# A feed-forward's residual addition moves to VectorE, straight from PSUM

## The edit

The down product's PSUM bank is read by VectorE, which adds it to X in place. ScalarE's copy, GpSimd's addition, the buffer `o_sb` and the semaphore `o_out` are gone. TensorE's next down product waits for `added` where it waited for `o_out`. On VectorE the addition stands behind `ve_turn` of the next tile and ahead of `qi.ve_power`; at the end, both last additions stand behind the last `ve_turn`.

```diff
-        o_sb = sb("o_sb", [P, 2, D])
...
         def pe_down(pe, t):
             if not known_below(t, 1):
-                pe.wait_ge(o_out, t)
+                pe.wait_ge(added, t)
...
-        def act_result(act, t, par):
-            act.wait_ge(down_done, t + 1)
-            if not known_below(t, 2):
-                act.wait_ge(added, t - 1)
-            act.activation(o_sb[:, par], o_ps, ACT.Copy).then_inc(o_out, 1)
-
-        def pool_add(pool, t, par):
-            pool.wait_ge(o_out, t + 1)
+        def ve_result(ve, t):
+            ve.wait_ge(down_done, t + 1)
             x = tile_of(e.X, t)
-            pool.tensor_tensor(x, x, o_sb[:, par], ALU.add).then_inc(added, 1)
+            ve.tensor_tensor(x, o_ps, x, ALU.add).then_inc(added, 1)
...
                 qi.act_magic(act, tile(0), least)
-                if tile(-2) is not None:
-                    act_result(act, tile(-2), par)
...
                 if tile(-1) is not None:
                     ve_turn(ve, tile(-1))
+                if tile(-2) is not None:
+                    ve_result(ve, tile(-2))
                 qi.ve_power(ve, tile(0))
...
-                if tile(-2) is not None:
-                    pool_add(pool, tile(-2), par)
                 pool_restore_i(pool, qi_tile, par)
...
                 ve_turn(ve, BATCHES - 1)
+                ve_result(ve, BATCHES - 2)
+                ve_result(ve, BATCHES - 1)
...
-                pool_add(pool, BATCHES - 2, 0)
-                pool_add(pool, BATCHES - 1, 1)
...
                 act_turn(act, BATCHES - 1)
-                act_result(act, BATCHES - 2, 0)
-                act_result(act, BATCHES - 1, 1)
```

More of the change, by code:

```diff
@@ L1979, in phase_ffn @@
         up_done, silu_done, inner_done = sem("up_done"), sem("silu_done"), sem("inner_done")
-        i_turned, i_hid, i_lod, down_done, o_out, added, stored = (
-            sem(n) for n in ("i_turned", "i_hid", "i_lod", "down_done", "o_out", "added", "stored"))
+        i_turned, i_hid, i_lod, down_done, added, stored = (
+            sem(n) for n in ("i_turned", "i_hid", "i_lod", "down_done", "added", "stored"))
         def tile_of(x, t):
```

## The computation

```python
def _mx_linear(x2d, w):
    return _mx_dequant(x2d) @ _mx_dequant(w).T
...
gate = _mx_linear(x2d, gate_w)
up = _mx_linear(x2d, up_w)
h = jax.nn.silu(gate) * up
out = _mx_linear(h, down_w)
...
x = x + _L1_ffn_ref(_layernorm(x, axis=-1), L1_ffn_gate_w, L1_ffn_up_w, L1_ffn_down_w)
```

## Where the time went without the edit

| what | us |
|---|---|
| median of 3 executions | 1727.82 |
| lowest, highest | 1723.0, 1729.22 |
| the profiled execution | 1727.22 |
| its span | 1725.4 |
| PE busy | 1545.4 (90%) |
| DVE (VectorE) busy | 875.0 (51%) |
| ACT (ScalarE) busy | 649.4 (38%) |
| POOL (GpSimd) busy | 648.1 (38%) |

### One profiled run, no edit

The page is one execution under the profiler, slowest core; times in us unless marked ns, Lnnn a source line. Parts: engine busy times, 40 slices in busy tenths (PEclk is TensorE's granted clock), DMA queues, the critical chain, the costliest instruction groups (busy, mean ns, idle before and its releaser), DMA issues. The chain is left out here.

```text
span 1725.4 us, 25959 instructions
## 1 busy us (share of the span) xinstructions
PE 1545.4 (90%) x9584; PEld 1331.9 (77%) x9584; DVE 875.0 (51%) x1670; ACT 649.4 (38%) x1885; POOL 648.1 (38%) x519
## 2 busy tenths in 40 slices
PE   2569999999999948999999999978899999758887
PEld 2469999989999947777777777765799999647676
DVE  6543343433446765333333333446666667557875
ACT  0334444434444432222222222215455555434442
POOL 4114331331335530263543627222444444124544
PEclk8779999999999967999999999988999999979999
DMA  5020110010000010000010100032000000000000
GB/s 201 1 103 1 74 49 2 2 44 6 1 1 1 1 54 1 0 29 26 12 43 0 53 0 0 0 106 68 1 2 1 1 0 1 1 1 10 12 10 19
DMA packets 13899, 40.43 MB, mean 23 GB/s; under 512 B 1648, under 2 KB 8112, under 8 KB 12144
## 3 DMA queue, kind: packets, MB, share of 16 engines
q1 hardware_dynamic: 12960, 36.43, 6.2%
q10 hardware_dynamic: 848, 2.76, 0.4%
HBM read 37.09 MB, written 2.10 MB: 23 GB/s over the span
## 5 line engine op out<-in xcount | busy, mean ns | idle before, releaser
L1034 POOL TENSOR_TENSOR in_lo<-inner,in_hi 128x512 fp32r<-128x512 f32 x100 | 128.4, 1284 | 299.6 <-ACT in_hi L993 299.5
L1017 DVE TENSOR_TENSOR gated<-m_bank,silu 128x512 f32<-128x512 f32 x100 | 69.1, 691 | 280.4 <-PE m_bank L795 279.1
L988 ACT ACTIVATE silu<-m_bank 128x512 f32<-128x512 f32 x100 | 59.7, 598 | 354.0 <-PE m_bank L795 354.0
L601 POOL TENSOR_TENSOR b_prob<-b_prob,b_rec 128x512 f32<-128x512 f32 x64 | 66.7, 1042 | 306.3 <-DVE b_rec L570 306.3
L793 PE MATMUL m_bank<-m_hT_hi,m_hi 128*128 128x512 f32 x400 | 157.8, 395 | 0.5 <-ACT silu L988 0.5
L794 PE MATMUL m_bank<-m_hT_lo,m_hi 128*128 128x512 f32 x400 | 157.3, 393 | 0.0
L795 PE MATMUL m_bank<-m_hT_hi,m_lo 128*128 128x512 f32 x400 | 157.0, 392 | 0.0
L515 ACT ACTIVATE b_prob<-b_prob,b_nmax 128x128 f32<-128x128 f32 x256 | 99.3, 389 | 86.5 <-DVE b_nmax L564 86.5
L1567 ACT ACTIVATE t_prob<-t_bank,t_nmax 128x128 f32<-128x128 f32 x256 | 90.5, 369 | 91.1 <-DVE t_nmax L1641 91.1
L793 PE MATMUL m_bank<-m_hi,in_hi 128*128 128x256 f32 x400 | 122.1, 305 | 0.2 <-POOL in_lo L1034 0.2
L795 PE MATMUL m_bank<-m_hi,in_lo 128*128 128x256 f32 x400 | 111.6, 279 | 0.0
(11 more groups left out here) (310 smaller groups left out, 4463.5 us busy)
## 6 DMA issues: line engine op xcount, KB each, us to landing
m_raw<-in_w_moe SPq DMA_DIRECT2D x20, 448.0 KB, 3.5
w_raw<-in_w_attn SPq DMA_DIRECT2D x6, 1024.0 KB, 5.1
fw_raw<-in_w_ffn SPq DMA_DIRECT2D x1, 3072.0 KB, 10.1
fw_raw<-in_w_moe SPq DMA_DIRECT2D x5, 448.0 KB, 9.1
X<-in_x SPq DMA_DIRECT2D x4, 512.0 KB, 13.4
fw_raw<-in_ctxT ACTq DMA_DIRECT2D x1, 2048.0 KB, 12.2
a_ctxn<-in_ctx SPq DMA_DIRECT2D x1, 2048.0 KB, 19.2
w_raw<-in_w_attn SPq DMA_DIRECT2D x1, 2048.0 KB, 17.2
```

The lines of the kernel that those rows point to most:

```text
L601: pool.tensor_tensor(prob[:, h], prob[:, h], over_groups(rec[:, j % 2, h]), ALU.mult).then_inc(norm_done, 1)
L988: act.activation(silu[:, i % 2], g_ps[i % 2][:], ACT.Silu).then_inc(silu_done, 1)
L1017: ve.tensor_tensor(gated[:, par], u_ps[par][:], silu[:, par], ALU.mult).then_inc(gated_done, 1)
L1034: pool.tensor_tensor(in_lo[:, i % RING], inner[:, i % 2], in_hi[:, i % RING].bitcast(F32), ALU.subtract).then_inc(in_lod, 1)
```

## On the chip

Run time went up by 0.51%.

| | before | after |
|---|---|---|
| median of 12 executions, us | 1726.79 | 1735.13 |
| lowest, highest, us | 1722.63, 1729.98 | 1730.48, 1740.08 |
| span of the profiled execution, us | 1725.4 | 1733.6 |

The ratio is 1.0051, with a 95% interval of 1.0038 to 1.0065: the kernel is slower by about 8 us, where 4.5 us were forecast.

What follows compares the result with a forecast made beforehand. VectorE was taken to bound the steady feed-forward: about 12 steady tiles at 0.35 us give 4.2 us, the other two and the tail 0.3 us, so 1727.8 + 4.5 = 1732.3 us, between 1724 and 1738.

Steps and rivals of the forecast that it cites:

- VectorE sets the pace, and an operation put on it costs 0.35 us a tile: Steady feed-forward tiles: VectorE has no gap but two waits, so the added operation lengthens the loop by 0.35 us a tile.
- The addition does not wait for its matmuls: VectorE between lines 2093 and 1922: the addition's matmuls end before the transposes line 2093 waits for, so no wait.
- ScalarE's copy and GpSimd's addition are off the loop, so that taking them away gives nothing: Steady tiles: removing the copy (0.27 us delay to silu) and GpSimd's 0.7 us addition is mostly off the loop.
- The end is a trade that uses up its gain, 0.3 us in all with the last tiles: Kernel's end: one operation replaces two, but the last down projection waits longer; other two tiles and tail add 0.3 us.
- The slow case, a later mask that makes each tile pay 0.7 us: Line 1922's later mask delays ScalarE's magic and silu until the product waits; 14 tiles pay 0.7 us each: 1737.6 us.

## Afterwards

### Why the prediction was right in its direction and short in its size

**The main cause.** The kernel is 8.3 us slower by the medians (1726.79 to 1735.13 us, ratio 1.0051, 1.0038 to 1.0065), where 4.5 us were forecast. In the profiled executions two things make up the change's part. First, about 4 us: VectorE runs the feed-forward's tiles in a loop without a gap but for two waits, and the new addition stands in the gapless stretch. Ten steady tiles went from 116.76 to 120.06 us, 0.33 us each. With the addition moved a few lines up, into the 1.88 us in which VectorE waits for the transposes, the ten tiles took 116.76 us again. Second, 3.4 us in the profiled execution: behind the last tile's maximum the kernel took 23.28 us where it took 19.88 us, because TensorE ran the last eight transposes (1.97 us against 1.03 us) and the last 24 matmuls (5.5 us against 3.0 us) at a granted clock of 0.50. With TensorE's idle gaps of the end filled with matmuls into an unused bank, all of them ran at 1.00 and the end took 20.00 us, against 19.70 us for the kernel before with its gaps filled. The remaining 0.9 us of the profiles' difference lies ahead of the feed-forward's first maximum, in code that is the same, and is within what that code varies by from one profile to the next (8.2 us over eight).

**The number.** The forecast gave a chance of 0.86 to a change within 0.5% and 0.10 to a larger loss; the measured 0.51% lies on that line, with an interval on both sides of it. The forecast time, 1732.3 us, is 2.8 us short and not 3.8 us only because it started from 1727.8 us, the median of three executions, where twelve give 1726.79 us: that is luck.

**VectorE sets the pace, and an operation put on it costs 0.35 us a tile: right.** The addition cost 0.33 us a tile, the time from its start to the next operation's. The record is 0.41 us long, but the records of neighbours overlap. From the first to the last tile this gave +3.9 us (174.93 to 178.86 us), where 4.2 us were forecast for the steady part.

**The addition does not wait for its matmuls: right.** No idle time stands in front of it in the steady tiles.

**ScalarE's copy and GpSimd's addition are off the loop, so that taking them away gives nothing: right.** ScalarE's wait for VectorE grew from 1.47 to 1.80 us as the copy went. With the addition in VectorE's gap and the copy gone, the steady tile is what it was.

**The end is a trade that uses up its gain, 0.3 us in all with the last tiles: the trade right, the term mis-sized.** The last down product did wait longer behind the transposes (2.34 us instead of 1.50 us, +0.84), and the single addition did save 0.77 us behind the last matmul (3.50 to 2.73 us). With the gaps filled in both kernels, and so the clock held up, the ends differ by 0.30 us, the size of the forecast's term. What the forecast did not ask was at which clock TensorE would run the end. The end grew by 3.4 us in the profiled execution, more than ten times the term. The sign stood in the trace of the kernel before: a gap of 4.06 us on TensorE ahead of the last but one down product, and matmuls of 0.41 us among those of 0.28 us behind it. They were hidden only because GpSimd was still busy with the last tile until 0.3 us before the transposes behind them started. The change let this product start earlier and finish well ahead of GpSimd, so TensorE sat idle for 3.16 us there, and the clock was low for what followed.

**The slow case, a later mask that makes each tile pay 0.7 us: not what happened.** Its time, 1737.6 us, is near the measured one by chance, but every steady tile paid 0.33 us once. The later mask on VectorE did not push anything on ScalarE into the loop.

**What stays open.** How many executions end at the lower clock. With tile 13 alone moved to VectorE, and with one of the new kernel's gaps filled, the slow stretch fell on the last but one down product, though that product comes behind the same idle time of 2.34 us as in the kernel after, where it ran at the full clock. The Trainium skill says in "TensorE: Matmul & The Clock Gate", in its part on the clock gate, that the hardware judges TensorE's activity on a timer that runs on its own and is not reset by a kernel, so that the place of a change differs from run to run. No run here shows the timer, but the traces agree that the place differs: of six profiles with idle gaps in the end, three have the slow stretch in the last transposes and matmuls (ends of 21.71, 23.28 and 23.50 us) and three in the down product ahead of them (19.88, 20.04 and 21.15 us); in the two with filled gaps there is none. The times fit a loss in many executions: 1.0051 as changed, 1.0016 (1.0001 to 1.0031) with the gaps filled. The whole kernel's mean granted clock, averaged over 12 executions, points the same way: 0.9493 as changed and 0.9520 with the gaps filled, though these were measured in different sets. But with only the last three tiles moved to VectorE the ratio is 1.0007 (0.9991 to 1.0023), and with tile 13 alone 0.9997 (0.9985 to 1.001), which doesn't exclude that the mean loss is small. The 3.4 us are shown for the profiled execution, not for the median.

### What to carry to other kernels

When work moves to the engine that sets the pace, its price is its start-to-start time and its place: 0.33 us a tile in the gapless stretch, nothing in a wait of the same engine whose inputs are ready. Before a removed operation is booked as free, look at what it was holding back; here its removal let TensorE finish early and go idle ahead of the work that ends the kernel. In the end of a kernel, read the granted clock of TensorE stretch by stretch and compare the lengths of equal matmuls, before and after: a slow stretch that hides behind another engine can come out.

### What the runs showed of the hardware

An idle TensorE is not harmless when it is off the path: in the kernel after the change, 60 useless matmuls (18, 24 and 18) in its gaps took the end from 23.28 to 20.00 us. Eight transposes slow down with the clock as matmuls do, 1.97 us at 0.50 against 1.03 us at 1.00. And two kernels whose TensorE program is the same up to that point ran the same 24 matmuls behind the same 2.34 us of idle time differently: one all of them at the full clock (3.10 us from the first to the end of the last), the other 15 of them wholly or partly at the lower one (4.56 us).
